# Softplus of dt in the prologue of a state-space block: one ScalarE function instead of five steps

## What was changed

Softplus becomes one ScalarE function that reads PSUM and writes dt. The passes on VectorE and their semaphores go, and waits on the parts become waits on dt. ScalarE's order of casts, copies and softplus steps is rewritten, and the function tables loaded by hand are others, at other places.

```diff
@@ -701,8 +701,7 @@
                     e.wait_ge(gated, 2 * CT - 1)
                     e.wait_ge(xd_lo, 1)
                 if c >= 2:
-                    e.wait_ge(relu_done, c - 1)
-                    e.wait_ge(softp_done, c - 1)
+                    e.wait_ge(dt_done, c - 1)
                 for n in range(NB):
                     mm = product(e, psum[:, dt_slot(c) + n], [
                         (cut(wdt, slice(None), slice(c * P, (c + 1) * P)),
@@ -796,8 +795,7 @@
             x_dbl_rows(1)
 
             e.wait_ge(consts_cast, 2)
-            e.wait_ge(relu_done, CT)
-            e.wait_ge(softp_done, CT)
+            e.wait_ge(dt_done, CT)
             turn_dtu(0)
             turn_dtu(1)
             turn_bc(1)
@@ -1135,21 +1133,11 @@
                 e.wait_ge(ld[name], 16)
                 nc.scalar.activation(w[0][:], raw[:], ACT.Copy).then_inc(mw_hi[n], 1)
 
-            def magnitude(c):
+            def softplus(c):
                 if c == 0:
                     e.wait_ge(gated, 2 * CT)
                 e.wait_ge(dtp_made, c + 1)
-                if c >= 2:
-                    e.wait_ge(dt_done, c - 1)
-                nc.scalar.activation(softp[c % 2][:], two(dt_slot(c)), ACT.Abs, bias=bdt[:, c:c + 1]).then_inc(sp_abs, 1)
-
-            def decayed(c):
-                e.wait_ge(sp_abs, c + 1)
-                nc.scalar.activation(softp[c % 2][:], softp[c % 2][:], ACT.Exp, scale=-1.0).then_inc(sp_exp, 1)
-
-            def logarithm(c):
-                e.wait_ge(sp_exp, c + 1)
-                nc.scalar.activation(softp[c % 2][:], softp[c % 2][:], ACT.Ln, bias=ones_col[:]).then_inc(softp_done, 1)
+                nc.scalar.activation(dt[:, c], two(dt_slot(c)), ACT.Softplus, bias=bdt[:, c:c + 1]).then_inc(dt_done, 1)
 
             def cast(b):
                 e.wait_ge(ld[f"idx{b % 2}"], 16 * (b // 2 + 1))
@@ -1203,33 +1191,26 @@
             tanh(7)
             cast(9)
             high(6)
-            nc.scalar.preload_act_table_set("natural_log_exp_and_others")
             high(7)
             nc.scalar.activation(aneg[:], alog, ACT.Exp).then_inc(aneg_exp, 1)
+            nc.scalar.preload_act_table_set("softplus")
             cast(10)
             x_dbl_high(0)
             cast(11)
             high(8)
             high(9)
-            magnitude(0)
+            softplus(0)
             cast(12)
-            decayed(0)
             high(10)
-            logarithm(0)
+            softplus(1)
             cast(13)
-            magnitude(1)
-            decayed(1)
-            logarithm(1)
-            magnitude(2)
+            softplus(2)
             x_dbl_high(1)
             high(11)
-            magnitude(3)
-            decayed(2)
-            decayed(3)
+            softplus(3)
+            nc.scalar.preload_act_table_set("exp_and_others")
             high(12)
             high(13)
-            logarithm(2)
-            logarithm(3)
             bct_copy(0)
             x_dbl_high(2)
             bct_copy(1)
@@ -1533,17 +1513,6 @@
                 e.wait_ge(xd_hi, 1)
                 nc.vector.tensor_tensor(dtin[1][:, 0, 0:TOK], two(X_SLOT), f32(dtin[0][:, 0, 0:TOK]),
                                         ALU.subtract).then_inc(xd_lo, 1)
-
-            def relu_part(c):
-                e.wait_ge(dtp_made, c + 1)
-                e.wait_ge(sp_abs, c + 1)
-                nc.vector.tensor_scalar(dt[:, c], two(dt_slot(c)), bdt[:, c:c + 1], 0.0,
-                                        ALU.add, ALU.max).then_inc(relu_done, 1)
-
-            def add_parts(c):
-                e.wait_ge(softp_done, c + 1)
-                e.wait_ge(relu_done, c + 1)
-                nc.vector.tensor_tensor(dt[:, c], dt[:, c], softp[c % 2][:], ALU.add).then_inc(dt_done, 1)
 
             e.wait_ge(group_made, KG)
             def dt_times_x(c, a, b):
@@ -1601,23 +1570,15 @@
             low(8)
             low(9)
             mask(10)
-            relu_part(0)
             mask(11)
             mask(12)
-            add_parts(0)
-            relu_part(1)
             low(10)
-            add_parts(1)
-            relu_part(2)
             mask(13)
             low(11)
-            relu_part(3)
             dt_times_x(0, 0, 1)
             dt_times_x(1, 0, 1)
             low(12)
             low(13)
-            add_parts(2)
-            add_parts(3)
             dt_times_x(2, 0, 1)
             dt_times_x(3, 0, 1)
```

## What the kernel has to compute

```python
x_dbl = xc @ W_x
dt_in = x_dbl[..., :R]
Bm = x_dbl[..., R:R + S]
Cm = x_dbl[..., R + S:]
dt = jax.nn.softplus(dt_in @ W_dt + b_dt)
A = -jnp.exp(A_log)

def step(h, ins):
    u_t, dt_t, B_t, C_t = ins
    dA = jnp.exp(dt_t[:, :, None] * A)
    h = dA * h + dt_t[:, :, None] * B_t[:, None, :] * u_t[:, :, None]
    y_t = jnp.einsum('bds,bs->bd', h, C_t)
    return (h, y_t)
```

## The kernel as it stood

| what | value |
| --- | --- |
| time, median of 3 (lowest, highest) | 870.82 us (870.11, 873.42) |
| profiled execution: time, span | 871.31 us, 869.5 us |
| busy over the span: PE, DVE, ACT, POOL | 93%, 74%, 60%, 53% |
| 66 to 84 us (18 us), busy: PE, DVE, ACT, POOL | 17.19, 17.48, 15.64, 0.00 us |
| granted TensorE clock, 66 to 84 us | 1.00 |
| one ScalarE pass over 128x1024: Abs, Exp, Ln | 1.12, 1.05, 1.15 us |
| one VectorE pass over 128x1024: positive part, sum | 1.28, 1.21 us |
| ScalarE table load at 55.71 us | 1.28 us |

### Its profile

How to read it: one execution, slowest core, us unless ns; L and a number is a source line. 1 busy time by engine, 2 the same in 40 slices (tenths; PEclk the granted TensorE clock), 3 DMA queues, 4 the chain that set the end, 5 groups by cost and what they waited for, 6 DMA issues and landing times.

```text
span 869.5 us, 16300 instructions
## 1 busy us (share of the span) xinstructions
PE 810.2 (93%) x6032; PEld 705.7 (81%) x6032; DVE 643.1 (74%) x1115; ACT 522.9 (60%) x993; POOL 462.0 (53%) x516
## 2 busy tenths in 40 slices
PE   5989789879889899998999999999999999999998
PEld 4666677769767778877989999899999999998877
DVE  6989999999897666557666676666776666767754
ACT  6878999999873221135656556556565555656322
POOL 3521899989991703616555465554655545554100
PEclk9999899999999899999999999999999999999999
DMA  7663611211101301761011110111110111203000
GB/s 249 215 205 120 246 42 57 63 42 49 49 26 36 109 1 37 263 246 37 13 37 50 37 43 11 35 50 37 50 28 11 49 38 49 76 4 132 1 25 25
DMA packets 29742, 62.93 MB, mean 72 GB/s; under 512 B 2688, under 2 KB 15776, under 8 KB 29152
## 3 DMA queue, kind: packets, MB, share of 16 engines
q1 hardware_dynamic: 29664, 61.89, 21.4%
HBM read 48.05 MB, written 13.83 MB: 71 GB/s over the span
## 4 chain that ended last, share of the span: by engine, by line
PE 63%; POOL 8%; DVE 5%; ACT 5%; issue 5%; POOLq 0%; ACTq 0%; DVEq 0%
PE psum L316 19%; PE psum L317 18%; PE psum L318 18%; POOL weighted L2038 8%; PE psum L1030 7%; ACT decay L1244 2%; DVE neg_max L1790 1%; PE psum L1017 1%; DVE oT_lo L1810 1%; ACT oT_hi L1392 1%; DVE states L1636 1%; ACT scaledT L1263 1%; ACT probs L1375 1%; DVE f_tanh L1695 0%; DVE hid_lo L1749 0%
## 5 line engine op out<-in xcount | busy, mean ns | idle before, releaser
L1929 POOL TENSOR_SCALAR probs<-probs,row_inv 128x128 f32<-128x128 f32 (+7 forms) x128 | 96.9, 757 | 182.2 <-DVE row_inv L1796 182.1
L2038 POOL TENSOR_TENSOR weighted<-states,rows 128x512 f32<-128x512 f32 x128 | 155.2, 1251 | 7.7 <-DVE states L1636 5.8
L1386 ACT ACTIVATE pT_hi<-psum 128x512 fp32r<-128x512 f32 (+2 forms) x186 | 84.2, 487 | 101.1 <-PE psum L1030 101.1
L1375 ACT ACTIVATE probs<-psum,neg_max 128x128 f32<-128x128 f32 (+7 forms) x128 | 95.2, 743 | 24.0 <-DVE neg_max L1790 19.8
L1804 DVE TENSOR_TENSOR pT_lo<-psum,pT_hi 128x512 fp32r<-128x512 f32 (+2 forms) x186 | 96.9, 549 | 10.5 <-ACT pT_hi L1386 9.3
L1790 DVE TENSOR_REDUCE neg_max<-psum 128x1 f32<-128x128 f32 (+7 forms) x128 | 95.5, 747 | 7.8 <-PE psum L1017 7.3
L743 PE MATMUL psum<-ident,scaledT 128*128 128x128 f32 x496 | 80.7, 287 | 19.9 <-DVE states L1636 13.1
L1244 ACT ACTIVATE decay<-dt,aneg 128x512 f32<-128x512 f32 x124 | 88.7, 715 | 7.1 <-DVE states L1636 6.9
L1030 PE MATMUL psum<-ident,probs 128*128 128x128 f32 x576 | 85.4, 275 | 5.2 <-DVE pT_lo L1804 4.1
L318 PE MATMUL psum<-pT_hi,v_lo 128*128 128x256 f32 (+1 forms) x308 | 86.7, 282 | 0.0
L317 PE MATMUL psum<-pT_lo,v_hi 128*128 128x256 f32 (+1 forms) x308 | 86.6, 281 | 0.0
(11 more groups left out here) (209 smaller groups left out, 2251.0 us busy)
## 6 DMA issues: line engine op xcount, KB each, us to landing
rows<-bc_dram SPq DMA_DIRECT2D x33, 256.0 KB, 3.2
xn<-q_dram SPq DMA_DIRECT2D x16, 512.0 KB, 4.0
idx<-in_indices SPq DMA_DIRECT2D x8, 696.0 KB, 5.5
wq_raw<-in_Wq SPq DMA_DIRECT2D x8, 512.0 KB, 3.9
q_dram<-qstage SPq DMA_DIRECT2D x1, 4096.0 KB, 13.5
q_dram<-qstage SPq DMA_DIRECT2D x1, 3072.0 KB, 13.6
wgu_hi<-wgu_dram SPq DMA_DIRECT2D x2, 1392.0 KB, 7.7
wgu_lo<-wgu_dram SPq DMA_DIRECT2D x2, 1392.0 KB, 8.1
```

What stands on the lines that cost most here:

```text
L1375: nc.scalar.activation(dst, src, ACT.Exp, bias=neg_max[:, h, i:i + 1], accum_out=row_sum[:, h, i:i + 1]).then_inc(exp_done, 1)
L2038: nc.gpsimd.tensor_tensor(weighted[c], state(j), rows[s % 3][:], ALU.mult).then_inc(weighed, 1)
```

## A guess before measuring

The prediction took the broadcast row of B, then the last x_dbl rows, to bound the scan loop's start; an earlier start shifts the loop without shortening it. 870.8 - 1.0 = 869.8 us, range 867.2 to 872.6.

## Measured

About level: a run takes 0.37% less time than it did.

| what | before | after |
| --- | --- | --- |
| time, median of 20 runs (lowest, highest) | 870.98 us (868.67, 874.57) | 867.50 us (864.41, 874.38) |
| ratio, 95% interval | 1 | 0.9963 (0.9948 to 0.9977) |
| busy: PE, DVE, ACT, POOL | 810.2, 643.1, 522.9, 462.0 us | 811.5, 632.4, 516.2, 460.7 us |

The change makes the kernel faster by 0.37%, 3.2 us (0.0037 x 871; 2.0 to 4.5 by the interval). The profiled execution after the change took 871.66 us, span 869.5 us, granted clock 0.984. It is one of the longest of the 20, so its span can't be set against that of before; its prologue can. A second profile of the same kernel stands in the first experiment.

What follows compares the result with a forecast made beforehand.

Steps and rivals of the forecast that it cites:

- the engines' freed time would be mostly slack: Prologue, 67 to 84 us: most of the ScalarE and VectorE passes removed per channel tile falls into slack.
- ScalarE's earlier copy of B: ScalarE after the third softplus: the copy of B starts near 75.15 instead of 76.11 us, 0.95 us earlier.
- PE's gap of 0.81 us before the last build: PE before the last weight build: the 0.81 us it idles is all that the last x_dbl rows move by.
- steps beside the copy of B: DMA queue and PE: store and row load stop waiting behind a VectorE low part's store; PE's 0.81 us idle goes.
- The steps to GpSimd's first drive: Prologue's end: row lands near 82.7 us, x_dbl rows come at about 83.2, so GpSimd starts 1.4 us earlier than 84.65.
- the x_dbl rows: GpSimd's wait before the loop: these rows take over from the row load, moving only 0.81 us, to about 83.2.
- Softplus would cost as much as the Abs pass: ScalarE's third softplus: starts when its matmul ends at 74.04 us, takes 1.10 us, ends near 75.15.
- The way to slower: ScalarE: Softplus costs three passes, 3.3 us; copy of B about 3 us late, about 874 us; slower by over 0.5%: 0.08.
- the last term of the sum: Scan loop, filled by both engines: GpSimd starts 1.4 us earlier, ScalarE 0.8, so the loop keeps about 1.0 us.

Runs made afterwards that it cites:

- the first experiment: The changed kernel run once more, unaltered, against the kernel before: 867.95 us (6 runs), ratio 0.9950 (0.9934 to 0.9966).

## Afterwards

### Why the prediction was right in the direction and in most steps of the start, and wrong in the size

The prediction was 869.8 us (867.2 to 872.6), a gain of 1.0 us, within 0.5% of before. The median came out at 867.50 us, 3.2 us or 0.37% faster (2.0 to 4.5 us by the interval): inside the range, near its lower end, and three times the gain that was forecast.

The main cause is VectorE's freed time, through an earlier start of GpSimd's weighing of the states. Starts are counted from ScalarE's copy of x_dbl (the product from which dt, B and C are taken; it starts at 62.69 us before the change, at 62.66 and 63.72 in two profiles of the changed kernel), since the prologue's beginning moves by up to 1.9 us between executions. In the changed kernel the weighing starts 25.43 us behind this copy, where it started after 27.73 us. With VectorE's eight passes put back, their results unused, it started after 27.71 us and the kernel took 871.79 us, a ratio of 0.9993 (0.9976 to 1.0010) to before; with ScalarE's time put back instead it started after 25.48 us, and the ratio was 0.9944 (0.9925 to 0.9963). With GpSimd alone held back by two of its own products, and VectorE and ScalarE as early as in the changed kernel, the ratio was 1.0004 (0.9989 to 1.0019). So GpSimd's start decides, and VectorE's passes decided it. VectorE's first scan, which reads GpSimd's first drives, moves with it (24.12 us behind the copy before, 22.60 after, 24.62 with the two products); whether the loop follows the weighing or this scan, no run here tells apart.

Point by point:

- That the engines' freed time would be mostly slack was right for ScalarE and wrong for VectorE. The prediction let ScalarE's earlier copy of B, which is stored and loaded back as GpSimd's row, lead the sum (0.95 us; it came 1.09 us earlier). The copy was not needed: with it made 0.78 us later again, the first drive started within 0.05 us of the changed kernel. What counted was the low part of one of the FFN's weight builds (each has a high and a low part, which are stored), which VectorE now made in time: PE's gap of 0.81 us before the last build went, and that part's store, behind which the row load is issued, went out at 77.39 us instead of 79.53. The prediction had both, as steps beside the copy of B.
- The steps to GpSimd's first drive (dt times x times the row of B, for the loop's first four steps) came out. The row load was forecast to be issued near 78.2 us and was at 77.94, against 80.08; the x_dbl rows were forecast to take over as the last wait, and the first drive to start at about 83.2 us; it started at 83.20, released by PE, against 84.65. That the last figure was hit to the hundredth is luck: the x_dbl rows were forecast to move by 0.81 us and moved by 1.05 (PE's last matmul of them ended at 82.94 us instead of 83.99), and GpSimd began 0.26 us behind them, for which the sum had no term.
- That Softplus would cost as much as the Abs pass was right: 1.11 us for 128x1024 against 1.12. The way to slower, three passes' worth, didn't occur, and the added table load (1.28 us, at 78.14) lay in ScalarE's idle time.
- The step that failed is the last term of the sum: GpSimd 1.4 us earlier and ScalarE 0.8, so the loop keeps about 1.0. It let GpSimd's four first drives keep their old length. They took 5.81 us beside VectorE's last products and 4.94 us after the change, with VectorE done before GpSimd starts; so the weighing came not 1.4 but 2.33 us earlier. ScalarE, too, was 1.05 us earlier and not 0.8; and the loop didn't follow the mean of the two: with GpSimd alone held back, the gain went.
- Five unused VectorE products put beside the first drives of the changed kernel made them 6.37 us long, with their start unchanged, and took the ratio to 0.9983 (0.9966 to 1.0000); they also held the first scan back by 1.9 us, so this ratio is not the price of the longer drives alone. The Trainium skill says in "GPSIMD Engine Reference", section "Specifications", that GpSimd's SBUF interface is shared with VectorE and contended by VectorE instructions with two SBUF inputs. The traces agree: the product of dt and x, which reads two SBUF tiles, goes with drives of up to 1.71 us, while the first scans, whose decay lies in PSUM, run beside drives of 1.27 us.

What stays open is the size beyond 2.3 us; a part of it goes with the granted TensorE clock. In the profiles the clock stands at 1.00 (2.4 GHz), but for single stretches at 0.50 (1.2 GHz). The windows of PE (us, busy us, granted clock, DMA share, GB/s) before the change, with such a low stretch at 405 us:

```profile
310.00:330.00 20.00, 18.84 (x115) 1.00 0.00 0
400.00:410.00 10.00, 7.71 (x53) 0.83 0.16 41
405.00:408.00 3.00, 3.00 (x16) 0.50 0.00 0
```

and in the first profile of the changed kernel, with one at 320 us:

```profile
310.00:330.00 20.00, 18.84 (x90) 0.74 0.00 0
320.00:329.00 9.00, 9.00 (x38) 0.50 0.00 0
400.00:410.00 10.00, 7.72 (x63) 1.00 0.01 2
```

No row tells what set them off: PE had been idle for 2.29 us up to 404.02 in the first and for 1.16 us up to 317.00 in the second, but for 1.16 us up to 317.07 in the second profile of the changed kernel too, where the clock stays at 1.00 from 320 to 329.

ScalarE's first copy of a gated tile behind the scan loop splits an execution into the loop and what follows. It stands here before the change, in the first profile of the changed kernel and in its second:

```profile
264.06 1.09 ACT L1309 ACTIVATE inner_hi<-psum 128x512 fp32r<-128x512 f32 x2 [7.29 <-PE psum L843]
```

```profile
262.15 1.08 ACT L1289 ACTIVATE inner_hi<-psum 128x512 fp32r<-128x512 f32 x2 [7.29 <-PE psum L841]
```

```profile
261.54 1.08 ACT L1289 ACTIVATE inner_hi<-psum 128x512 fp32r<-128x512 f32 x2 [7.31 <-PE psum L841]
```

Up to it, counted from the copy of x_dbl, the three took 201.37, 199.49 and 197.82 us: the changed kernel is 1.88 and 3.55 us ahead. In the first two the clock fell to 0.50 twice between 96 and 262 us (at 105 and 235 us, at 177 and 231 us), in the third not once between 96 and 286 us. So with as many low stretches the loop ends 1.9 us earlier, near the 2.3 us of the start, and about 0.8 us more went with each low stretch less (an estimate from these single profiles, half of 199.49 less 197.82).

From that copy to the end took 605.4 us before, 607.4 in the first profile of the changed kernel, 605.2 with VectorE's passes put back, where the clock is low at 400 us too, and 603.5 to 603.7 in five others that have neither low stretch (spans less the start of that copy, as 865.2 - 261.54 in the second profile of the changed kernel). So a low stretch cost 1.5 to 3.9 us where PE is the limit, and the first profiled execution of the changed kernel lost there the 1.9 us that it had gained in the loop. Of its 20 runs, 14 had a mean clock of 0.992 and took 867.07 to 868.42 us; the ones at 0.984 and 0.982 took 871.66 and 874.38.

The mean clock alone isn't the gain: at 0.992 the two kernels are 3.0 us apart (medians of 19 and 6 executions, 867.5 and 870.6). But it goes with GpSimd's start: it was 0.992 or more in 22 of 26 executions of the changed kernel and in 6 of 9 with ScalarE's passes put back, but in 8 of 49 of the kernel before that were timed beside the experiments, in 2 of 12 with VectorE's passes put back and in none of the 12 with GpSimd alone held back by two of its products. So a later start by itself makes low stretches more frequent here; by which step isn't shown. This last delay of the weighing, 2.7 us, cost 3.6 us against the 20 runs of the changed kernel (0.0041 of 871; plus or minus 1.8, both intervals put together), which leaves one for one possible.

### What to carry to other kernels

Passes taken off an engine in a prologue are worth what the last wait before the main loop gives: follow that wait back through the queues and the other engines (here VectorE's low part, PE's last build and a row load behind its store), and check by which engine's start the loop runs. When an engine comes free earlier, look for what it ran beside: the duration of a neighbour's instructions in the old trace may hold its waiting, and the smallest duration in the group shows how long they take alone. A difference of a few microseconds between two single profiles can be the clock's; compare the start of stretches, and the medians.

### What the runs showed of the hardware

GpSimd's products and those of VectorE that read two SBUF tiles hold each other up in whole instructions. With VectorE's passes put back, GpSimd's first product took 1.98 us and the others 1.26; the difference, 0.72, is about one VectorE product of 128x512 (0.68 us). In the kernel before, one such VectorE product took 1.76 us instead of 0.68. The Trainium skill says in "SBUF — State Buffer", in the section "SBUF: two separate sides", that the SBUF port pair shared by the two engines is an exclusive lock, held for a whole instruction while the other engine blocks; these durations agree.

Softplus has a function of its own on ScalarE at the price of the others, 1.11 us for 128x1024 from PSUM, behind a table load of 1.28 us.
